# Softmax attention in two parts of queries, and one written order of work behind the linear attention

**Profiler page.** The page is one execution under the profiler, slowest core; times in us unless marked ns, Lnnn a source line. Parts: engine busy times, 40 slices in busy tenths (PEclk is TensorE's granted clock), DMA queues, the critical chain, the costliest instruction groups (busy, mean ns, idle before and its releaser), DMA issues.

```text
span 637.5 us, 9733 instructions
## 1 busy us (share of the span) xinstructions
PE 561.3 (88%) x3056; PEld 378.8 (59%) x3056; DVE 395.5 (62%) x843; ACT 260.2 (41%) x489; POOL 226.9 (36%) x364
## 2 busy tenths in 40 slices
PE   4799999999999999999977876888898978689995
PEld 3467676776867768677755544544343423368883
DVE  4756556465564655656346787797787840168885
ACT  4545434244242342431412333115565667334542
POOL 2607236072260631616315445002121221346652
PEclk9999999999999999999989799557999998799998
DMA  8920000000000000000300000000000000000000
GB/s 274 389 110 1 1 1 2 1 0 0 0 0 0 0 0 0 0 0 0 117 1 1 0 1 1 1 3 2 2 3 2 2 3 1 1 1 17 8 17 25
DMA packets 8126, 15.69 MB, mean 25 GB/s; under 512 B 1568, under 2 KB 5280, under 8 KB 7584
## 3 DMA queue, kind: packets, MB, share of 16 engines
q1 hardware_dynamic: 8096, 15.31, 6.8%
HBM read 14.12 MB, written 1.05 MB: 24 GB/s over the span
## 4 chain that ended last, share of the span: by engine, by line
PE 66%; DVE 11%; ACT 6%; POOL 6%; issue 6%; DMA 2%; SPq 2%; DVEq 0%; POOLq 0%; ACTq 0%
PE banks L974 9%; PE banks L880 7%; PE banks L882 7%; PE banks L881 7%; PE banks L1187 5%; ACT exps L823 5%; PE banks L961 5%; PE banks L944 4%; PE banks L874 4%; PE banks L963 4%; PE banks L952 4%; DVE max_part L1552 3%; PE banks L1168 3%; PE banks L1144 2%; PE banks L936 2%
## 5 line engine op out<-in xcount | busy, mean ns | idle before, releaser
L1552 DVE TENSOR_REDUCE max_part<-banks 128x2 f32<-128x768 f32 (+2 forms) x80 | 87.3, 1116 | 19.1 <-PE banks L1154 14.0
L823 ACT ACTIVATE exps<-banks 128x1024 f32<-128x1024 f32 (+1 forms) x80 | 71.7, 939 | 44.8 <-PE banks L1168 44.6
L702 ACT ACTIVATE gelus<-biased 128x512 f32<-128x512 f32 x64 | 40.1, 629 | 87.1 <-DVE biased L1368 86.4
L595 POOL TENSOR_SCALAR_AFFINE_SELECT exps<-exps 128x256 f32<-128x256 f32 (+1 forms) x48 | 23.4, 495 | 132.3 <-ACT exps L823 132.3
L1368 DVE TENSOR_TENSOR biased<-banks,expert_bias 128x512 f32<-128x512 f32 x64 | 44.4, 729 | 26.4 <-PE banks L882 24.7
L974 PE MATMUL banks<-wo_sb,oT 128*128 128x256 f32 x256 | 59.0, 379 | 0.0
L1144 PE MATMUL banks<-kT_all,qT_all 64*128 64x384 f32 (+3 forms) x192 | 43.3, 476 | 15.0 <-ACT exps L823 11.1
L464 POOL TENSOR_SCALAR moe_var<-moe_mv 128x1 f32<-128x1 f32 x16 | 4.4, 276 | 145.2 <-DVE moe_mv L1264 145.2
L880 PE MATMUL banks<-expert_high,moe_xnT 128*128 128x512 f32 x128 | 55.1, 430 | 0.4 <-DVE biased L1368 0.4
L974 PEld LDWEIGHTS banks<-wo_sb,oT 128*128 128x128 f32 x256 | 47.6, 190 | 9.7 <-issue 3.8
L481 POOL TENSOR_TENSOR q_rot<-rot_c,rot_s 128x512 f32<-128x512 f32 x32 | 42.4, 1326 | 29.9 <-DVE rot_c L1278 28.9
(11 more groups left out here) (158 smaller groups left out, 1194.9 us busy)
## 6 DMA issues: line engine op xcount, KB each, us to landing
wq_raw<-in_wqT SPq DMA_DIRECT2D x4, 512.0 KB, 7.7
expert_raw<-in_expert_w SPq DMA_DIRECT2D x1, 2048.0 KB, 13.5
wo_sb<-in_woT SPq DMA_DIRECT2D x1, 2048.0 KB, 13.7
wkv_raw<-in_wkvT SPq DMA_DIRECT2D x2, 512.0 KB, 5.0
intra_sb<-in_intra SPq DMA_DIRECT2D x1, 1024.0 KB, 8.9
expert_bias<-in_expert_b SPq DMA_DIRECT2D x1, 1024.0 KB, 14.1
out<-xs SPq DMA_DIRECT2D x8, 128.0 KB, 1.7
xs<-in_x SPq DMA_DIRECT2D x1, 896.0 KB, 10.8
```

Of the source, the lines that this page charges most:

```text
L823: act.activation(exps[:, e % EXPS, :, 0:n * len(pairs)], two_banks[homes["exp", g, i][0]][:, :, 0:n * len(pairs)], ACT.Exp).then_inc(exp_d ...
L1552: dve.tensor_reduce(dst, src, AX.X, ALU.max).then_inc(max_read, 1)
```

**Old kernel.**

| what | before |
|---|---|
| time, median of 3 runs | 639.07 us (638.8 to 642.03) |
| the profiled execution: its own time, its span | 638.96 us, 637.5 us |
| mean granted TensorE clock | 0.943 of full speed |
| TensorE (PE) busy | 561.3 us, 88% |
| VectorE (DVE) busy | 395.5 us, 62% |
| ScalarE (ACT) busy | 260.2 us, 41% |
| GpSimd (POOL) busy | 226.9 us, 36% |
| PE share of the chain that ended last | 66% |

**Computes.**

```python
def norm(x):                      # _layernorm, eps 1e-5, no weights
    return (x - mean(x)) / sqrt(var(x) + 1e-5)

def attn_a(x):                    # linear attention, causal with decay; T 1024, D 256, 16 query and 4 key heads of 128
    q, k, v = rope(heads(x @ wq.T)), rope(heads(x @ wk.T)), heads(x @ wv.T)
    for each chunk:
        scores = (q @ k.T) * diag
        o = scores @ v + (q * q_dec) @ kv
        kv = blk * kv + (k * k_dec).T @ v
    return merge(o) @ wo.T

def attn_b(x):                    # causal softmax attention; 16 heads of 16
    q, k, v = rope(heads(x @ Wq.T + bq)), rope(heads(x @ Wk.T + bk)), heads(x @ Wv.T + bv)
    att = softmax(where(causal, q @ k.T / 4, -inf))
    return merge(att @ v) @ Wo.T + bo

def ffn(x):                       # 8 experts of 256 x 256, the best 2 by the router
    gates = top-2 softmax of (x @ router_w + router_b), scaled to sum 1
    out = sum over e of gates[e] * gelu(x @ expert_w[e] + expert_b[e])
    return out @ out_w + out_b

x = x + attn_a(norm(x))
x = x + ffn(norm(x))
x = x + attn_b(norm(x))
x = x + ffn(norm(x))
```

**Patch.** The softmax stage takes the first half of the queries for all four groups of heads, then the second half; maxima are found and placed per half and pair of heads, 16 times instead of 8 with half the columns. All work behind the linear attention, of every engine, stands in one written list of slots (`order_text`, some 1,000 slots, shortened here): each engine walks the list and issues what is its own. `@n` is the PSUM bank, or the first of two banks, that a slot writes; any of the first seven banks serves scores, projections, transposes and expert products, and TensorE waits until the slots that held the banks before have been read. Behind the linear attention the normalizing goes from VectorE to ScalarE (scale and shift), for which GpSimd computes the shift, and ScalarE makes all copies of the transposed queries and keys. Values are written straight into a tile with a column of ones for each head. The experts keep four gelu results instead of eight, so that mixing begins earlier. The loops over chunks of all stages are written out. The rest of the dispatch and of the helpers is as in the lines shown.

```diff
+EARLY = NC - 1
+VALUE = DB + 1
+TILES = W // P
...
-        gelus = sb("gelus", [P, E, D], F32)
+        gelus = sb("gelus", [P, E // 2, D], F32)
...
-        v_tok = sb("v_tok", [P, NC, D], F32)
-        v_group = sb("v_group", [P, 2, NC, GB, 32], F32)
-        max_part = sb("max_part", [P, GB, HALF * NC], F32)
-        max_all = sb("max_all", [P, 2, 2, NC], F32)
-        max_halves = sb("max_halves", [P, 4, 2, HALVES, NC], F32R)
+        v_all = sb("v_all", [P, NC, HB * VALUE + 32 - VALUE], F32)
+        max_part = sb("max_part", [P, HALF * PAIRS, 2, HALF, TILES], F32)
...
+        def unit_tiles(f):
+            if f == 0:
+                return [[(0, 0), (1, 0)], [(2, 0)], [(3, 0)]]
+            return [[(t, 0)] for t in range(TILES, NC)] + [[(4, 1), (5, 1)], [(6, 1)], [(7, 1)]]
+
+        max_pieces = [(u, tiles) for u in range(HALF * PAIRS) for tiles in unit_tiles(u // PAIRS)]
+
+        exp_pieces = [(f, g, kb, pairs) for f in range(HALF) for g in range(NG) for kb in range((f + 1) * TILES)
+                      for pairs in ([[0, 1]] if (f + 1) * W - kb * P <= W // 2 else [[0], [1]])]
+        quads = [(f, g, kb) for f in range(HALF) for g in range(NG) for kb in range((f + 1) * TILES)]
...
+        order_text = """
+            soft_stats0 casts0 base7 soft_moments0 soft_stats1 soft_rsqrt0 stats7 moments7 rsqrt7 soft_normalize0
+            soft_moments1 soft_turn0@0 soft_stats2 soft_rsqrt1 normalize7 soft_copy0 turn_norm7@1 qk0@0 pads0
...
+            read_max39 turn_max9@2 copy_max9 score_max41@2 divide3 score_max42@4 read_max40 turn_out0@6 copy_out0
+            read_max41 out0@6 score_exp25@0 read_max42 score_max43@2 exponent25 read_max43 score_exp26@4
+            score_exp27@0 exponent26 weigh16 soft_residual0 stats8 soft_base1 exponent27 moments8 score_exp28@2
...
+            score_max79@4 weigh39 read_max78 out3@6 read_max79 outs5@0 turn_norm9@1 sums6 expert32@2 stage15
+            normalize10 divide5 turn_max15@3 soft_residual3 outs6@4 copy_max15 stats11 soft_base4 expert33@5 divide6
+            bias32 expert34@6 bias33 gelu32 moments11 rsqrt11 turn_norm10@0 score_exp67@2 score_exp68@4 bias34
...
+        def read_order():
+
+            slots, homes, held = [], {}, {}
+            for token in order_text.split():
+                name, _, at = token.partition("@")
+                kind = name.rstrip("0123456789")
+                slot = kind, int(name[len(kind):])
+                slots.append(slot)
+                if at:
+                    before = []
+                    for b in range(int(at), int(at) + (2 if kind in PAIR_OF_BANKS else 1)):
+                        if b in held and held[b] not in before:
+                            before.append(held[b])
+                        held[b] = slot
+                    homes[slot] = int(at), before
+            return slots, homes
...
+        PAIR_OF_BANKS = ("score_max", "score_exp")
+        NARROW = ("turn_norm", "route", "turn_mixed", "project", "soft_turn", "v", "turn_out", "out")
+        slots, homes = read_order()
+        max_order = [n for kind, n in slots if kind == "score_max"]
...
+        def home(*slot):
+            first = homes[slot][0]
+            if slot[0] in PAIR_OF_BANKS:
+                return two_banks[first // 2]
+            return bank[first][:, 0:D] if slot[0] in NARROW else bank[first]
...
+        def linear_chunks(eng, step):
+
+            step(0, None, None)
+            step(1, 0, None)
+            if EARLY < NC - 1:
+                with eng.Fori(2, NC - EARLY + 1) as i:
+                    step(i, i - 1, None)
+            for k in range(EARLY):
+                lin = NC - EARLY + k
+                step(lin + 1 if lin < NC - 1 else None, lin, k)
 
...
             def gelu(n, j):
                 act.wait_ge(expert_read, 4 * n + j + 1)
-                if j:
-
-                    wait(act, mix_step, MIX * n - (MIX - 2 * j))
-                act.activation(gelus[:, 2 * j:2 * j + 2, :].rearrange("p e d -> p (e d)"), biased[:, j % 2, :],
+                if j < 2:
+                    wait(act, mix_step, MIX * (n - 1) + 4 + 2 * j)
+                elif j == 2:
+                    act.wait_ge(mix_first, 2 * (n + 1))
+                else:
+                    act.wait_ge(mix_step, MIX * n + 2)
+                pair = 2 * (j % 2)
+                act.activation(gelus[:, pair:pair + 2, :].rearrange("p e d -> p (e d)"), biased[:, j % 2, :],
                                ACT.Gelu_apprx_tanh).then_inc(gelu_done, 1)
...
+            def keep(n, k):
+
+                act.wait_ge(stackT_done, 4 * n + k + 1)
+                pairs = slice(k % 2 * PAIRS // 2, (k % 2 + 1) * PAIRS // 2)
+                act.copy((kT_all if k // 2 else qT_all)[:, pairs, chunk_cols(n)],
+                         home("stack", 4 * n + k)[:].rearrange("p (h t) -> p h t", t=P)).then_inc(stack_read, 1)
...
+            def scale_and_shift(n, c, L, first):
+
+                act.wait_ge(L.s_shift, n - first + 1)
+                wait(act, L.s_xT, n)
+                act.activation(L.xn[:], xs[:, c, :], ACT.Identity, scale=L.rstd[:], bias=L.shift[:]).then_inc(L.s_xn, 1)
...
+            for kind, n in slots:
+                if kind == "copy_norm":
+                    copy_moe_norm(n, home("turn_norm", n))
+                elif kind == "normalize":
+                    scale_and_shift(n, n % NC, LF, EARLY)
+                elif kind == "soft_normalize":
+                    scale_and_shift(n, n, LB, 0)
...
+            def deviation(n, L):
+
+                alone(pool, L.s_mv, n + 1)
+                pool.tensor_scalar(L.var[:], L.mv[:, 1:2], EPS, None, ALU.add).then_inc(L.s_var, 1)
+                pool.wait_ge(L.s_var, n + 1)
+                wait(pool, L.s_xn, n)
+                pool.tensor_tensor(L.rstd[:], L.var[:], minus_half[:], ALU.pow).then_inc(L.s_rstd, 1)
+                pool.wait_ge(L.s_rstd, n + 1)
+                pool.tensor_scalar(L.shift[:], L.mv[:, 0:1], L.rstd[:], -1.0, ALU.mult, ALU.mult).then_inc(L.s_shift, 1)
...
+            def take_home(kind, n):
+                for slot in homes[kind, n][1]:
+                    pe.wait_ge(*released(slot))
+                return home(kind, n)
...
+            def score_exp(i):
+                f, g, kb, pairs = exp_pieces[i]
                 q0, n, diagonal = exp_span(f, kb)
-                ps = take_home(("exp", g, i))
-                if i < 2:
-                    pe.wait_ge(aux_ready[g][i], ALL_AUX)
...
                 if moe is not None:
-                    add_bias(moe, 3, X_BANK)
+                    mix(moe, 2, 4)
+                    add_bias(moe, 3, bank[X_BANK[3]])
                 if lin is not None:
                     weigh(lin, 3)
                 if is_known(lin, 0):
                     for j in range(4 + 1):
                         split_experts(j)
                 if moe is not None:
-                    mix(moe, 2, E)
+                    mix(moe, 4, E)
                 if lin is not None:
```

More of the change, by code:

```diff
@@ L274, in exp_span @@
             return q0, (f + 1) * W - q0, q0 == kb * P
[L276 to L324, removed]
@@ L326, in hybrid_block, with quad_of @@
-        homes = score_homes()
-        def released(slot):
[L330 to L342, removed]
+        def quad_of(i):
+            return quads.index(exp_pieces[i][:3])
@@ L444, in _, with place_maxima, store @@
                 sp.dma_start(dst, src).then_inc(soft_loaded, 16)
[L445 to L451, removed]
-                            sp.dma_start(qT_all[row:row + 1, 2 * g + p, :].bitcast(F32), maxT[src:src + NC, :]).then_inc(aux_ready[g][p], 16)
-            with sp.Fori(0, NC) as i:
-                sp.wait_ge(moe_res, i + (NC + 1))
-                sp.dma_start(out_rows[:, i, :], xs[:, i, :]).then_inc(out_stored, 16)
+            sp.wait_ge(lin_res, NC)
+            for dst, src in mask_loads:
+                sp.dma_start(dst, src).then_inc(mask_loaded, 16)
+            def place_maxima(u):
+                f, pair = divmod(u, PAIRS)
+                sp.wait_ge(maxT_ready, u + 1)
+                for h in range(2):
+                    for half in range(HALVES):
+                        row = h * P // 2 + AUX + half
+                        src = 32 * (u % 2) + (h * HALVES + half) * TILES
+                        sp.dma_start(qT_all[row:row + 1, pair, f * W:(f + 1) * W].bitcast(F32),
+                                     maxT[src:src + TILES, :]).then_inc(aux_ready[u], 16)
+            def store(c):
+                sp.wait_ge(moe_res, NC + c + 1)
+                sp.dma_start(out_rows[:, c, :], xs[:, c, :]).then_inc(out_stored, 16)
+            for kind, n in slots:
+                if kind == "copy_max":
+                    place_maxima(n)
+                elif kind == "residual" and n >= NC:
+                    store(n - NC)
             sp.wait_ge(out_stored, 16 * NC)
@@ L621, in _, with soft_base_of @@
-            for slot in softmax_slots:
-                kind, g, i = slot
```

(287 more changed lines are left out.)

701 lines of the change are left out of this document (252 added, 449 removed).

**Predicted.** TensorE was taken to bound the stretch from 326 us without filling it; 35 us of idle time and 6 us of clock gain came off 639 us, giving 598 us, between 577 and 626.

**After the run.** Faster: a run takes 6.1% less time than it did.

| what | before | after |
|---|---|---|
| time, median | 638.93 us (636.32 to 642.03, 4 runs) | 599.31 us (596.81 to 603.78, 4 runs) |
| the profiled execution: its own time, its span | 638.96 us, 637.5 us | 596.81 us, 595.1 us |
| mean granted TensorE clock | 0.943 | 0.983 |
| PE, DVE, ACT, POOL busy | 561.3, 395.5, 260.2, 226.9 us | 545.8, 378.3, 281.9, 228.0 us |

The ratio of after to before is 0.9386, with a 95% interval of 0.931 to 0.9461: 6.1% faster. The profiled execution of the changed kernel is the fastest of its four, so the two spans differ by more (42.4 us) than the two medians (39.6 us). The first fence has the windows of after that answer to the earlier trace rows, with the same columns; only the last window ends earlier.

A forecast was written before the change was run, and what follows sets the result against it.

The forecast's parts named there:

- the linear attention would not change: Up to 326 us: TensorE is busy for 300.1 of 310 us at clock 1.00, so that part was expected to stay.
- VectorE would fall to about 200 us: From 326 us on: VectorE, busy 213.9 us, loses stack copies and normalizing to ScalarE and cannot bound.
- 35 us out of TensorE's idle time: From 326 us on: overlapping the stages leaves 22 of 57.3 us idle and gives back 35 us.
- 6 us out of TensorE's busy time: Maxima's stretch: 25.0 us of TensorE work at half clock would take 12.5 at full; half of that gain, 6 us, counted.
- the sum of 41 us: From 326 us on: the idle-time gain of 35 us plus the clock gain of 6 us, taken from 639 us.
- The way in which it might have become slower: Softmax scores: 160 pieces each waiting 0.48 us for ScalarE, 77 us idle, about 659 us; slower had chance 0.10.

**Why the prediction was right in its total and off in two of its terms.**

The main cause of the 6.1% is the interleaving: the written list lays the softmax into the projections and the second routed layer into the softmax, in time in which TensorE was idle or ran at a lower clock. With the changed kernel's list sorted into three stages, and all else as changed, the kernel took 654.2 us, 2.3% more than before the change; with only the second routed layer moved behind the softmax it took 630.9 us, with only the softmax moved behind the projections 624.6 us, and the two single losses (31 and 23 us) add up to the loss of both (54 us). Not all of the 54 us is what interleaving gains over a good staged order: the sorted list was written to be interleaved, and the kernel before, staged but for two steps of its tail, took 638.9 us. How the changed parts would do in a list written for stages was not run.

- The prediction held that the linear attention would not change. Right: TensorE was busy for 300.1 us of the 310 before and for 299.4 after.
- It held that VectorE would fall to about 200 us behind the linear attention and would not bound. Right: 199.1 us in the trace, and with norms and copies given back to VectorE (216.3 us) the kernel took 603.6 us, not told apart from the changed kernel's 599.3.
- It took 35 us out of TensorE's idle time, leaving 22 of 57.3. The direction was right, and the size was off: 29.5 us stayed idle, 27.8 came out. Of what is left, one wait is 5.3 us at the start, where the kernel before waited 3.6 us: the list puts casts of late-loaded masks before ScalarE's first normalizing, which began 2.0 us after GpSimd's shift was ready, and with the normalizing back on VectorE the wait was 2.7 us. Another 4.7 us are waits for the maxima's DMA.
- It took 6 us out of TensorE's busy time, half of what one stretch of 30 us at half clock might give back. This was the larger miss, the term that was mis-sized: busy time fell by 14.6 us. The trace before already showed the clock below full in the neighbouring stretches too (0.87 over the projections, 0.93 over the rest of the softmax; 0.98 and 0.96 after). Busy time times granted clock, added up over the three stages, is an estimate of the work at full clock: 225.6 us before and 230.9 after, so the work did not shrink. That this term is the clock, and not less work, the sorted kernels show: they run the changed kernel's matmuls in another order, and TensorE is busy behind 326 us for 253.7 us (second layer behind), 254.6 us (softmax behind) and 262.0 us (both) against 239.6 us.
- The two misses offset each other, 7 us too much and 9 us too little, so the sum of 41 us met the trace's 42.4 and the 598 us met the measured 599.3. That the total came this close is luck; the mechanism was right, and the split was not.
- The way in which it might have become slower, a wait of 0.48 us before each of 160 score pieces, did not come: TensorE's waits for ScalarE before scores fell from 11.5 to 2.7 us.

The gain of the second part, the routed layer inside the softmax, rests on rows that are ready early. The first rows of the softmax's output are taken up at 436.8 us in the changed kernel and at 542.7 us in the kernel before, in these rows of the two traces (first GpSimd's copies ahead of the transposes before, then TensorE's transposes after; the times are the first and the last start):

```profile
L604 POOL COPY o_now<-o_tok x8: 394/397/399, 542.7 to 602.8; 128x256 f32<-128x256 f32 x4, 128x256 f32 x4
```
```profile
L1260 PE MATMUL banks<-ident,o_tok x16: 272/273/474, 436.8 to 536.3; 128*128 128x128 f32 x16
```

By the code this early start needs the first half of the queries to be finished for all four groups of heads before the second half begins; that part was not undone by itself, nor was the free choice of banks, so their own worth stays open beyond what the sorted kernels bound.

The Trainium skill, Perfetto Trace Analysis, section Optimization Strategy, says: "Sometimes, kernels have multiple regimes, where the most-contended engine changes over time. In those cases, performance may be improved by interleaving those regimes in addition to optimizing within each regime." The runs agree: sorting the regimes apart cost 54 us. The Trainium skill, Perfetto Trace Analysis, section Identifying the Most-Contended Engine, warns that matmul busy time is no good measure of how near TensorE is to its peak, because pipelined instructions look smaller in the trace. The trace agrees with the warning, here for another reason: 14.6 us of busy time went away at a higher granted clock, with about 1,670 matmuls behind 326 us in both kernels.

**What to carry to other kernels.**

Where stages have different busiest engines, count for each stage TensorE's idle time and its time at a lower granted clock, and look for independent work of the next stage to lay there; work laid into such time can cost its host stage nothing, as the second routed layer did here (the softmax ended at 532.6 us with it and at 534.1 without). Outputs that complete in parts let the next stage begin early: by the code, it is because the first half of the queries is done for all heads first that its rows could be taken up 106 us earlier here. Forecast the clock's share over all stages that are raised, not only over the worst one.

**What the runs showed of the hardware.**

Taking work away from TensorE did not make its stage shorter: the granted clock fell and idle time grew. From 404.5 us to the end of the softmax, the changed kernel ran 943 matmuls in 128.1 us, busy for 116.1 us at a mean granted clock of 0.96. With the second routed layer moved behind the softmax, 863 matmuls kept TensorE busy for 25.96 + 80.06 = 106.0 us of the 129.3 us from 404.5 to 533.8, at 0.88. Busy time fell by only 10.1 us, while the moved matmuls made it 23.9 us longer in the tail; idle time grew from 12.0 to 23.3 us, with the waits for the maxima's DMA up from 4.7 to 11.2 us. Whether the clock or the waits held the stage's length, no run separates. Most of the moved work had lain in this window of the changed kernel, its columns the busy times of TensorE, its weight loads, VectorE, ScalarE and GpSimd with their instructions, then the granted clock:

```profile
433.00:532.30 99.30, 90.62 (x682) 43.58 (x682) 64.63 (x117) 65.17 (x86) 24.11 (x55) 0.95 0.01 2
```

The granted clock in the maxima's stretch before the change (400 to 430 us) was 0.50, that is 1.2 of 2.4 GHz, although TensorE's records cover 25.0 of its 30 us; the chain that ended last ran there through VectorE's reductions of the maxima (26.3 us busy).

The times of one and the same changed kernel went with the clock: 596.81, 597.43, 601.19 and 603.78 us came at mean granted clocks of 0.983, 0.981, 0.971 and 0.966.
